# Mixture-of-experts blocks ordered by falling instead of rising token count behind expert 0

**Trace summary.** How to read it: one execution, slowest core, us unless ns; L and a number is a source line. 1 busy time by engine, 2 the same in 40 slices (tenths; PEclk the granted TensorE clock), 3 DMA queues, 4 the chain that set the end, 5 groups by cost and what they waited for, 6 DMA issues and landing times.

```text
span 883.0 us, 18833 instructions
## 1 busy us (share of the span) xinstructions
PE 814.3 (92%) x7260; PEld 723.7 (82%) x7301; DVE 619.6 (70%) x907; ACT 425.9 (48%) x611; POOL 265.0 (30%) x274
## 2 busy tenths in 40 slices
PE   1999989999999999996389899999999999999994
PEld 0667877777778777886289899999999999999994
DVE  6996475566655666777988968778777777676840
ACT  1733233344434444123167766666656667556640
POOL 4030010000000000331125845565564453454631
PEclk9999999999999999996589999999999999999997
DMA  4000200111001100634199978988887888878421
GB/s 140 1 2 1 96 1 1 48 48 48 18 30 48 48 0 1 241 135 166 25 323 375 361 246 285 291 272 255 269 263 274 272 245 246 264 263 270 113 41 20
DMA packets 73553, 133.42 MB, mean 151 GB/s; under 512 B 8364, under 2 KB 12792, under 8 KB 73524
## 3 DMA queue, kind: packets, MB, share of 16 engines
q1 hardware_dynamic: 66980, 119.85, 40.3%
q0 software_dynamic: 6544, 13.18, 6.5%
HBM read 122.69 MB, written 12.54 MB: 153 GB/s over the span
## 4 chain that ended last, share of the span: by engine, by line
PE 38%; issue 19%; POOL 16%; DMA 13%; DVE 9%; ACT 2%; POOLq 2%; SPq 0%; DVEq 0%; ACTq 0%
DMA out<-rows_out,idx_put 13%; PE ps L1356 7%; PE ps L1345 7%; POOL held L499 6%; PE ps L1257 5%; PE ps L1402 5%; PE ps L1342 4%; PE ps L1359 3%; DVE slots L798 2%; POOL idx_now L507 2%; POOL grow L511 2%; POOL idx_put L524 1%; POOL share_next L517 1%; POOL out L532 1%; POOL grow L510 1%
## 5 line engine op out<-in xcount | busy, mean ns | idle before, releaser
L1041 DVE TENSOR_TENSOR w_l<-raw,w_r 128x2048 bf16<-128x2048 f32 x96 | 217.7, 2282 | 1.6 <-ACT w_r L665 1.5
L665 ACT ACTIVATE w_r<-raw 128x2048 fp32r<-128x2048 f32 x96 | 181.4, 1907 | 0.7 <-DMA raw<-in_L_ffn_wo 0.7
L1471 PE MATMUL ps<-xT_l,w_r 128*128 128x0 bf16 x1024 | 155.7, 232 | 0.0
L1473 PE MATMUL ps<-xT_r,w_l 128*128 128x0 bf16 x1024 | 154.4, 233 | 0.0
L1466 PE MATMUL ps<-xT_r,w_r 128*128 128x224 f32 x1024 | 146.6, 286 | 2.8 <-DVE xT_l L1145 2.3
L1466 PEld LDWEIGHTS ps<-xT_r,w_r 128*128 128x128 f32 x1024 | 125.9, 194 | 1.4 <-issue 0.7
L1158 DVE TENSOR_TENSOR h_f<-ps,sil 128x448 f32<-128x448 f32 x64 | 39.9, 623 | 96.9 <-PE ps L1473 96.6
L1471 PEld LDWEIGHTS ps<-xT_l,w_r 128*128 128x128 bf16 x1024 | 96.7, 98 | 3.1
L465 POOL TENSOR_TENSOR pow_out<-pow_in,minus_half 128x9 f32<-128x9 f32 (+1 forms) x11 | 18.7, 1696 | 264.6 <-DVE pow_in L1021 261.5
L1473 PEld LDWEIGHTS ps<-xT_r,w_l 128*128 128x128 bf16 x1024 | 97.6, 97 | 0.1
L499 POOL TENSOR_TENSOR held<-ones 128x1 f32<-128x1 f32 x65 | 60.9, 937 | 102.7 <-DVE rows_out L1180 100.0
(11 more groups left out here) (258 smaller groups left out, 1596.4 us busy)
## 6 DMA issues: line engine op xcount, KB each, us to landing
raw<-in_L_ffn_w SPq DMA_DIRECT2D x64, 1024.0 KB, 6.7
raw<-in_L_ffn_wo SPq DMA_DIRECT2D x32, 1024.0 KB
raw<-in_L_gnn_W SPq DMA_DIRECT2D x16, 512.0 KB, 3.9
x_in<-in_x SPq DMA_DIRECT2D x1, 2304.0 KB
x_re<-in_x SPq DMA_DIRECT2D x9, 256.0 KB, 2.8
xn_rows<-xn SPq DMA_DIRECT2D x9, 256.0 KB, 2.5
out<-xt SPq DMA_DIRECT2D x9, 256.0 KB
grow<-xn_rows,idx_now POOLq DMA_INDIRECT x34, 6.2
```

What stands on the lines that cost most here:

```text
L665: s.activation(w_r[:, m, half, :], raw[piece][:, :], ACT.Copy).then_inc(rounded[piece], 1)
L1041: V.tensor_tensor(w_l[:, m, half, :], raw[piece][:, :], w_r[:, m, half, :].bitcast(F32), ALU.subtract).then_inc(rested[piece], 1)
L1471: T.matmul(into(j).shape_from_register(wide), w_top[:, mat, half, 2 * lo + 1:2 * (lo + P):2], xT_l[:, k, :].shape_from_register(wide), sta ...
L1473: last = T.matmul(into(j).shape_from_register(wide), w_l[:, mat, half, lo:lo + P], xT_top[:, k, 1:2 * SLOTS:2].shape_from_register(every_o ...
```

**Old kernel.**

| | before |
|---|---|
| median time | 885.27 us |
| profiled execution: its own time, its span | 884.73 us, 883.0 us |
| busy: PE, DVE, ACT, POOL | 814.3, 619.6, 425.9, 265.0 us |
| first matmul of the expert stage, last down product | 443.91 us, 869.57 us |
| start of one group of 8 FP32 matmuls to the next (16 BF16 matmuls between): block 0 | 453.68 to 455.44 us |
| the same, block 1 (down) | 483.83 to 485.34 us |
| the same, block 2 | 500.62 to 502.42 us |
| the same, block 3 | 524.95 to 526.89 us |
| the same, last block | 838.54 to 840.99 us |
| last step of the chain that ended last: DMA of the last row add | from 875.57 us, 4.44 us |

**Task.**

```python
x = x + _L0_gnn_ref(_layernorm(x), ..., W1, b1, W2, b2)      # two GCN layers, 1250 nodes
xn = _layernorm(x)
gate_logits = xn @ wg                                        # [1250, 16]
top_vals, top_idx = top_k(gate_logits, 2)
top_w = softmax(top_vals)
dense_w = sum(one_hot(top_idx, 16) * top_w[..., None], axis=-2)
for e in range(16):
    h = silu(xn @ w0[e]) * (xn @ w1[e])                      # w0, w1: [16, 512, 1024]
    out = out + dense_w[:, e:e+1] * (h @ wo[e])              # wo: [16, 1024, 512]
return x + out
```

**Patch.** The sign of the count in the key is turned. Expert 0 keeps its 65536 and stays first; behind it the expert with most tokens is now second and the one with fewest is last. Ties keep their order. The number of blocks, their widths and the code of every engine stay as they are; only the data in the tables differ.

```diff
             by_expert = lambda a: rt[:, a, :].unsqueeze(1).broadcast_to([P, X, X])
-            then(V.scalar_tensor_tensor(rt[:, 7, :], rt[:, 0, :], -float(X), rt[:, 8, :], ALU.mult, ALU.add))
+            then(V.scalar_tensor_tensor(rt[:, 7, :], rt[:, 0, :], float(X), rt[:, 8, :], ALU.mult, ALU.add))
             then(V.tensor_tensor(etab[:, :, :], by_expert(7), rt[:, 7, :].unsqueeze(2).broadcast_to([P, X, X]), ALU.is_gt))
```

**Predicted.** TensorE was taken to bound the expert stage (26.00 of 26.00 us busy). Minus 3.7 us for hole and slow clock, 0.4 for a gap and 0.5 at the end sum to minus 4.6 us: 880.7 us, range 878.3 to 884.3.

**Effect.** Change in run time: -0.59%.

The kernel after takes 879.95 us (median of 5 runs, 879.05 to 880.17); the kernel before, 885.27 us (5 runs, 883.14 to 886.04). The ratio is 0.9941, with a 95% interval of 0.9926 to 0.9955: faster by 0.6%. The profiled execution of the kernel after took 879.95 us itself, with a span of 878.2 us, against 884.73 and 883.0 us.

What follows compares the result with a forecast made beforehand.

Steps and rivals of the forecast that it cites:

- The step that sized the hole: Early expert blocks: TensorE waits 2.07 us for block 3's gather, then slow clock costs 1.6 us; together about 3.7 us.
- The small gap behind the narrowest block: Near 489 us in the kernel before: a gap of 0.4 us that may go as well.
- The step that failed: Early blocks: widest block second gives some 11 us more before the gather is needed, loads catch up; minus 3.7 us.
- GpSimd's chain "about as long": Early blocks: with wider blocks 1 and 2, GpSimd's chain was to stay about as long as before.
- the last DMA step: Kernel's end: last block narrow, second row add writes nothing, so the 4.44 us step may lose about 0.5 us.
- A new hole at the narrow end: Block before the last: late weight piece or gather, slow clock, 4.6 us lost, early hole unremoved: 889.9 us; slower given 0.04.

**Why the prediction was right in its sum and wrong in its reason.**

**The main cause.** In the kernel before, the narrowest block (70 tokens) had blocks behind it. TensorE is through with it in about 20 us, and VectorE, with the weights and its other work, had no gap from 475 to 488 us (13.00 of 13.00 us busy). GpSimd's two add instructions took 4.01 and 4.41 us there, so the row add landed late (at 492.97 us), the gather behind it, for two blocks on, was issued late (497.19 us), and TensorE waited 2.07 us for it and ran at half clock for some us after: 3.91 us together. Put last, the narrowest block has no next block's weights to prepare and no block that would wait for a gather. The number that shows it: with the rising order kept and only the 70-token expert moved to the end, the kernel took 879.65 us against 883.81 us of the kernel before on the same chip, a ratio of 0.9952, where the whole falling order had 0.9941 on another chip, with overlapping intervals. That VectorE's weight work is what holds GpSimd up is shown by the old order with that work halved: the four GpSimd operations fell from 15.9 to 5.6 us in sum, the hole went, and the kernel took 880.77 us. The hole was seen only with a 120-token block directly behind the 70-token one; what a wide block there would do is not shown.

**The forecast and its size.** 880.7 us was forecast and 879.95 us measured. The step that sized the hole (2.07 us of wait and 1.6 us of slow clock, 3.7 us in all) was right: the traces give 3.91 us. The changeovers gave 0.55 us where 0.4 was forecast, and the end 0.26 us where 0.5 was, so two small misses offset each other. The kernel before took 883.64 and 883.81 us on two other occasions, so part of the close agreement is luck.

**The small gap behind the narrowest block.** The prediction said that a gap of 0.4 us at the start of the block behind the 70-token one may go as well. It is part of a changeover that takes 2.03 us at least, and over all changeovers 0.55 us went.

**The step that failed: why the hole would vanish.** The prediction said that a wide block second gives GpSimd's chain 11 us more and lets the loads catch up. A run with the 220-token expert second and the others rising had just that. As the prediction said, the gather for the fourth block was then in time. But the hole moved on with the 70-token block to the next gather. The DMA engines had caught up before it: their share was 0.75 in the wide block and 0.39 and 0.64 in the stretch of the 70-token block in which GpSimd's add instruction took 4.03 us. Still the hole came behind that block and grew to 7.5 us: 887.71 us, 0.45% slower than the kernel before. Full DMA engines do not make the hole by themselves either. With VectorE's weight work halved in the old order, the DMA share stayed at 1.06, the gather was issued 8.1 us earlier, the hole went, and the time was 880.77 us (ratio 0.9958). Issuing the gather ahead of the wait for the row add removed the hole as well (880.91 us, 0.9973).

**GpSimd's chain "about as long".** The prediction treated GpSimd's times as its own. They depend on VectorE: the share copy of 4.67 us ends at 492.30 us, just as VectorE's two weight operations do (487.78 + 4.48 = 492.26 us):

```profile
487.78 4.48 DVE L1041 TENSOR_TENSOR w_l<-raw,w_r 128x2048 bf16<-128x2048 f32 x2
```

The same copy took 1.33 us with those operations halved. In the kernel before this copy cost nothing itself, as the row add landed only at 492.97 us. The add instructions made the delay: 6.51 us from the start of the first to the second and 9.24 us from there to the landing, against 2.47 and 6.04 us with VectorE's weight work halved. The second gather instruction, for whose rows TensorE waited, took 3.05 us, and 0.94 us with the work halved. VectorE's busy share is no measure of it. With only the 70-token block moved to the end, the 120-token block in its place kept VectorE busy for 19.70 of 20 us, more than the 19.46 us before, and the add instructions took 1.64 and 1.47 us. VectorE had gaps of 0.29 us in 13 there and none before; that such gaps let GpSimd through fits the traces, but no run shows it by itself. The Trainium skill, "SBUF — State Buffer", section "Who interferes with whom", says that a VectorE instruction with two SBUF inputs contends with a GpSimd instruction that reads SBUF. By that rule the weight operation, which reads two SBUF tensors, delays the copies, and the trace agrees with the 4.67 and 1.33 us.

**The end of the kernel.** The prediction expected to gain 0.5 us in the last DMA step. That step shrank by 1.5 us, from 4.44 to 2.94, but the span ends 7.2 to 7.4 us behind GpSimd's last DMA instruction in both kernels, so 0.26 us were gained. What the end waits for, the traces do not show.

**A new hole at the narrow end**, which the prediction named as the main risk, did not come. In the 120-token block, now the one before the last, TensorE turns the gathered rows with no wait. In the last block GpSimd's add instruction does stretch to 4.03 us again, but nothing hangs on it. A run with the 70- and 120-token blocks second and third and a 139-token block last lost the whole gain (884.64 us, ratio 1.0019), so an end narrower than 220 tokens is not a gain by itself.

**The clock.** Behind the 2.07 us wait the down groups stood 2.91 and 2.32 us apart instead of 1.81 us, and the granted clock was 0.68 over 508 to 513 us, a mixture of its two levels, 1.2 and 2.4 GHz: 0.50 from 508 to 511 us and back at 1.00 from 512 us. Two of these stretches:

```profile
508.00:509.00 1.00, 1.00 (x8) 0.93 (x8) 0.47 (x1) 1.00 (x3) 1.00 (x2) 0.50 0.99 287
512.00:513.00 1.00, 1.00 (x17) 1.00 (x15) 1.00 (x2) 0.10 (x1) 0.00 (x0) 1.00 0.34 119
```

The Trainium skill, "TensorE: Matmul & The Clock Gate", section "What's actually happening", names these same two states, and the trace agrees with 0.50 at the start of the stage and 1.00 in steady blocks.

**What to carry to other kernels.**

When work of uneven size runs through a pipeline with a fixed preparation for each item, try the smallest item where nothing is prepared behind it: last. In a trace, read the durations of tiny GpSimd operations: a 128x2 copy of 4.7 us, which took 1.3 us once VectorE had less to do, is a sign that another engine holds GpSimd up. Then follow its instructions by their starts to see which of the long ones delays the transfer; here it was the two adds and not the copy. A gather that is issued just before it is needed should not stand behind a wait for a store.

**What was not expected of the hardware.**

- An indirect DMA instruction of GpSimd is stretched too, not only its copies: 4.01 and 4.41 us beside VectorE operations on 128x2048 elements, 1.64 and 1.47 us with 128x1024. The length of VectorE's operation is not all: 1.64 and 1.47 us were measured beside 128x2048 too, in a 120-token block with gaps of 0.29 us in 13 on VectorE.
- The slow clock at the start of the expert stage does not last the same in every run. From the first to the third group of matmuls of block 0, the same work, 5.17 to 6.45 us passed in the eight profiled runs, so up to 1.3 us of scatter come from there alone.
- Two kernels with the hole scatter more than those without: the kernel before 880.43 to 886.61 us in 30 runs, and the one with the 70- and 120-token blocks second and third 882.29 to 887.5 us in 10, against 878.3 to 880.83 us (9 runs) with only the narrowest block moved to the end. The kernel with the 220-token block second has the largest hole and does not (886.25 to 888.89 us in 9 runs).
- Why the hole is 7.5 us when a 220-token block stands ahead of the 70-token one, and 3.9 us with one of 109 there, stays open. The gather's two instructions took 3.56 and 2.53 us with the 220-token block instead of 1.04 and 3.05, and no run takes that apart.
